# Five PSUM copies moved to ScalarE, and new orders for all engines, in the four tiles without tanh

**Trace summary.** How to read it: one execution, slowest core, us unless ns; L and a number is a source line. 1 busy time by engine, 2 the same in 40 slices (tenths; PEclk the granted TensorE clock), 3 DMA queues, 4 the chain that set the end, 5 groups by cost and what they waited for, 6 DMA issues and landing times.

```text
span 1463.6 us, 25616 instructions
## 1 busy us (share of the span) xinstructions
PE 1221.3 (83%) x8562; PEld 768.9 (53%) x8562; DVE 988.1 (68%) x2395; ACT 1033.4 (71%) x1750; POOL 204.2 (14%) x202
## 2 busy tenths in 40 slices
PE   5577777799888888988879888876679899899997
PEld 2356555454544445545445443331235567789996
DVE  3579998879999979999997998856541104511111
ACT  0223432499999979999979999999899996223331
POOL 1010111101011010110101102100330101322222
PEclk9578988799999989999998999887779999999998
DMA  6970000000000000000000000007223334466662
GB/s 211 347 219 1 0 0 0 0 1 4 1 4 3 0 12 1 2 2 0 2 6 7 3 1 3 3 1 298 101 74 122 97 105 124 146 186 177 177 181 66
DMA packets 49508, 98.41 MB, mean 67 GB/s; under 512 B 6920, under 2 KB 39304, under 8 KB 42760
## 3 DMA queue, kind: packets, MB, share of 16 engines
q1 hardware_dynamic: 40680, 88.17, 17.8%
q0 software_dynamic: 7152, 8.53, 3.4%
q10 hardware_dynamic: 1584, 0.53, 0.2%
HBM read 67.74 MB, written 30.28 MB: 67 GB/s over the span
## 4 chain that ended last, share of the span: by engine, by line
PE 34%; DVE 30%; ACT 22%; issue 9%; POOL 2%; DMA 1%; ACTq 1%; DVEq 0%; SPq 0%; POOLq 0%
ACT arena L681 18%; PE pa L1954 8%; PE pf L1974 7%; PE pr L1756 5%; PE pf L1701 2%; DVE arena L1120 2%; DVE arena L1133 2%; DVE arena L1078 2%; PE pf L1742 2%; DVE arena L942 2%; PE pf L1719 2%; DVE arena L1109 2%; PE pa L1645 1%; DVE arena L1082 1%; DVE arena L1135 1%
## 5 line engine op out<-in xcount | busy, mean ns | idle before, releaser
L681 ACT ACTIVATE arena<-arena 128x512 f32<-128x512 f32 x1248 | 775.8, 716 | 47.3 <-PE pr L1756 24.4
L1756 PE MATMUL pr<-arena 128*32 128x512 f32 x2496 | 354.0, 655 | 68.9 <-ACT arena L681 64.5
L1756 PEld LDWEIGHTS pr<-arena 128*32 128x32 f32 x2496 | 64.1, 113 | 245.0 <-ACT arena L681 170.2
L765 ACT ACTIVATE arena<-pa,arena 128x128 f32<-128x128 f32 x312 | 87.8, 377 | 137.2 <-PE pa L1954 136.7
L1954 PE MATMUL pa<-arena 128*128 128x128 f32 x1248 | 151.3, 280 | 12.6 <-ACT arena L765 8.8
L1954 PEld LDWEIGHTS pa<-arena 128*128 128x128 f32 x1248 | 148.8, 197 | 22.7 <-issue 16.7
L1974 PE MATMUL pf<-arena 128*128 x624 | 144.0, 383 | 0.7 <-issue 0.7
L1974 PEld LDWEIGHTS pf<-arena 128*128 128x128 f32 x624 | 116.4, 191 | 23.3 <-issue 7.7
L1495 DVE TENSOR_SCALAR arena<-arena 128x1 int32<-128x1 f32 x39 | 6.0, 154 | 149.4 <-PE pf L1941 149.4
L1509 DVE TENSOR_TENSOR arena<-pf,arena 128x256 f32<-128x256 f32 x39 | 16.6, 425 | 125.4 <-PE pf L1974 118.6
L587 POOL DMA_INDIRECT out<-arena x39 | 60.8, 1558 | 278.3 <-DVE arena L1511 263.2
(11 more groups left out here) (276 smaller groups left out, 1827.1 us busy)
## 6 DMA issues: line engine op xcount, KB each, us to landing
arena<-in_w SPq DMA_DIRECT2D x47, 1024.0 KB, 13.2
rows_d<-arena SPq DMA_DIRECT2D x1, 17028.0 KB, 60.9
arena<-rows_d SPq DMA_DIRECT2D x39, 132.0 KB
arena<-in_x SPq DMA_DIRECT2D x2, 1024.0 KB, 12.4
rho_d<-arena SPq DMA_DIRECT2D x64, 20.0 KB
arena<-rho_d SPq DMA_DIRECT2D x4, 320.0 KB, 3.4
arena<-in_mask SPq DMA_DIRECT2D x2, 616.0 KB, 9.8
arena<-in_w_up_t SPq DMA_DIRECT2D x1, 1024.0 KB, 9.8
```

The costliest lines, as they stand in the source:

```text
L681: nc.scalar.activation(ring[:, k % RING, :], feat_t[:, u, c, :], ACT.Tanh, bias=col).then_inc(h_ready, 1)
L765: v = nc.scalar.activation(hid_t[m % 2][:, n], hid_acc[:, n], ACT.Gelu_apprx_tanh, bias=bias_up[:, bass.ds(e * FC + f, 1)])
L1756: v = mm(pr[32 * j:32 * j + 32, :], window[:, c, 31 - r:63 - r], ring[:, kk % RING, :], start=r == 0 and c == 0, stop=last)
```

**Starting point.**

| what | value |
|---|---|
| median of three runs | 1467.82 us (1466.31 to 1468.27) |
| the profiled execution, its time / its span | 1465.36 us / 1463.6 us |
| TensorE busy | 1221.3 us, 83% of the span |
| VectorE busy | 988.1 us, 68% |
| ScalarE busy | 1033.4 us, 71% |
| chain that ended last, by engine | PE 34%, DVE 30%, ACT 22%, issue 9% |
| silu of the up product (L627), first and last start | 99.8 us, 241.1 us: 47.1 us per tile |

**Computes.**

```python
x = x + tanh(g_xattn[0]) * xattn0(layernorm(x), ctx)       # softmax attention, 16 heads
x = x + tanh(g_ffn[0])   * ffn0(layernorm(x))              # dense silu part + experts found by their keys
x = x + tanh(g_xattn[1]) * xattn1(layernorm(x), ctx)       # below
x = x + tanh(g_ffn[1])   * moe(layernorm(x))               # 8 experts, 2 for each row
# ffn0: sim = q . keys; the 8 best in x and y; the 8 best of their sums;
#       w = silu((h . down_embed) * softmax(scores)); sum of w * up_embed
# xattn1:
h = tanh(txt_proj[:, None] + feat_proj[:, :, None] + b)    # feat_proj = layernorm(x) @ W
rho = einsum('bftd,d->bft', h, w)
```

**Patch.** In `front_plain` five copies out of PSUM (`ffn_xn_t`, `att_att_t`, `att_xn_t`, `last_xn_t`, `ffn_feat`) are done by ScalarE, and the lists of all four engines are put in a new order. On TensorE the turn of the next tile's normed rows (`ffn_turn(j)`) stands after the first turn of the probabilities, the attention's `att_o` ahead of `ffn_down`, and the product with the keys ahead of `att_out`; `att_wo` comes after `ffn_out`, and the first scores of tile m ahead of the turn and the feature product of tile i. On ScalarE the silu of the up product stands between the two exponentials of the attention. `att_t` has words of its own in SBUF. `front_tanh` is unchanged.

```diff
--- before.py
+++ after.py
@@ -160,7 +160,7 @@
         prob_t = words(3 * 512).rearrange("p (k n) -> p k n", k=3)
         o_t = words(512).rearrange("p (q n) -> p q n", q=H // TQ)
         att = words(D)
-        att_t = a_xn_t
+        att_t = words(D).rearrange("p (c n) -> p c n", c=DC)
 
         n_xn = words(D)
         n_xn_t = words(D).rearrange("p (c n) -> p c n", c=DC)
@@ -538,8 +538,8 @@
             def front_plain(i):
                 j, m = i + 1, i + 3
                 rstd_f(j)
+                share_product(i)
                 rstd_a(m)
-                share_product(i)
                 rstd_n(i)
 
             def front_tanh(i, one=True, three=True):
@@ -668,6 +668,26 @@
                 act.wait_ge(w_turned, i * 2 + k + 1)
                 nc.scalar.copy(big2[:, 512 * k:512 * k + 512], pf[:, 0, :]).then_inc(w_t_ready, 1)
 
+            def ffn_xn_t(i):
+                act.wait_ge(f_turned, i + 1)
+                nc.scalar.copy(f_xn_t[:, :, :].rearrange("p c n -> p (c n)"), pa[:, 3, 0:D]).then_inc(f_xn_t_ready, 1)
+
+            def att_att_t(i):
+                act.wait_ge(att_turned, i + 1)
+                nc.scalar.copy(att_t[:, :, :].rearrange("p c n -> p (c n)"), pa[:, 1, 0:D]).then_inc(att_t_ready, 1)
+
+            def att_xn_t(i):
+                act.wait_ge(a_turned, i + 1)
+                nc.scalar.copy(a_xn_t[:, :, :].rearrange("p c n -> p (c n)"), pa[:, 0, 0:D]).then_inc(a_xn_t_ready, 1)
+
+            def last_xn_t(i):
+                act.wait_ge(n_turned, i + 1)
+                nc.scalar.copy(n_xn_t[:, :, :].rearrange("p c n -> p (c n)"), pf[:, 2, 0:D]).then_inc(n_xn_t_ready, 1)
+
+            def ffn_feat(i):
+                act.wait_ge(feat_made, i + 1)
+                nc.scalar.copy(feat_t[:, 0, :, bass.ds(i * P, P)], pf[:, 2, 0:D].rearrange("p (c n) -> p c n", c=DC)).then_inc(feat_done, 1)
+
             def ffn_pq(i):
                 act.wait_ge(pq_made, i + 1)
                 nc.scalar.copy(pq_t, pa[:, 3, :]).then_inc(pq_ready, 1)
@@ -681,23 +701,28 @@
                     nc.scalar.activation(ring[:, k % RING, :], feat_t[:, u, c, :], ACT.Tanh, bias=col).then_inc(h_ready, 1)
 
             def front_plain(i):
-                j, l = i + 1, i + 2
-                ffn_up_silu(i)
+                j, l, m = i + 1, i + 2, i + 3
                 ffn_exp(i)
                 att_exp(l, 0)
+                ffn_up_silu(i)
                 att_exp(l, 1)
                 att_prob_t(l, 0)
                 att_prob_t(l, 1)
                 att_prob_t(l, 2)
                 att_prob_t(l, 3)
                 att_prob_t(l, 4)
+                att_o(l)
                 ffn_last_silu(i)
-                att_o(l)
+                ffn_xn_t(j)
                 ffn_u_silu(i, 0)
                 ffn_u_silu(i, 1)
                 ffn_pq(j)
                 ffn_w_t(i, 0)
+                att_att_t(l)
                 ffn_w_t(i, 1)
+                att_xn_t(m)
+                last_xn_t(i)
+                ffn_feat(i)
 
             def front_tanh(i, tanh, two):
                 l = i + 2
@@ -1157,42 +1182,37 @@
                 dve.wait_ge(rho_out, n * 64 + 64)
                 nc.vector.tensor_copy(rho_rows, pr).then_inc(rho_ready, 1)
 
-            def front_plain(i, u):
+            def front_plain(i):
                 j, l, m = i + 1, i + 2, i + 3
                 ffn_norm(j)
-                att_norm(m)
                 att_shift(l, 0)
-                ffn_xn(j)
                 ffn_picked(i)
                 ffn_shares(i)
                 att_shift(l, 1)
                 ffn_columns(i)
+                ffn_xn(j)
                 ffn_gated(i)
                 ffn_weigh_last(i)
                 ffn_weigh(i, 0)
                 ffn_weigh(i, 1)
+                att_norm(m)
                 att_scale(l)
-                ffn_xn_t(j)
                 ffn_last_sum(i)
                 att_xn(m)
-                att_att_t(l)
                 ffn_sum(i, 0, True)
                 ffn_sum(i, 1)
-                att_add(l)
                 ffn_best(j)
                 ffn_grid(j)
                 ffn_shift(j)
                 ffn_limits(j)
+                ffn_row_hits(j)
                 ffn_add(i, True)
-                att_xn_t(m)
                 last_norm(i)
-                ffn_row_hits(j)
+                ffn_row_limits(j)
+                att_add(l)
+                att_q(m)
                 last_xn(i)
-                att_q(m)
-                last_xn_t(i)
-                ffn_row_limits(j)
                 ffn_row_least(j)
-                ffn_feat(i, u)
 
             def front_tanh(i, u, tanh, one, two, three):
                 j, l, m = i + 1, i + 2, i + 3
@@ -1304,7 +1324,7 @@
             ffn_row_limits(0)
             ffn_row_least(0)
             with dve.Fori(0, NTU) as i:
-                front_plain(i, 0)
+                front_plain(i)
             dve.wait_ge(zeroed, 16)
             for i0, n, u, it0, b2, b3 in FUSED:
                 with dve.Fori(0, n) as k:
@@ -1763,30 +1783,30 @@
                 att_scores(l, b2, 1)
                 ffn_g(i)
                 att_prob(l, 0)
+                ffn_turn(j)
                 att_prob(l, 1)
                 att_prob(l, 2)
                 att_prob(l, 3)
-                att_prob(l, 4)
                 att_pv(l, b2, 0)
                 att_pv(l, b2, 1)
+                att_prob(l, 4)
                 att_pv(l, b2, 2)
                 att_pv(l, b2, 3)
+                att_o(l)
                 ffn_down(i)
-                ffn_turn(j)
-                att_o(l)
-                att_out(l)
                 ffn_pq(j)
-                att_wo(l)
                 ffn_sims(j)
                 ffn_w(i, 0)
+                att_out(l)
                 att_turn(m)
                 ffn_w(i, 1)
                 ffn_out(i, 0)
                 ffn_out(i, 1)
+                att_wo(l)
                 att_q(m)
+                att_scores(m, b3, 0)
                 last_turn(i)
                 ffn_feat(i)
-                att_scores(m, b3, 0)
 
             def front_tanh(i, b2, b3, tanh):
                 j, l, m = i + 1, i + 2, i + 3
```

**Effect.** Run time went down by 0.81%.

The changed kernel takes 1455.82 us (median of three, 1453.03 to 1458.04) against 1467.82 us: a ratio of 0.9919, 95% interval 0.9901 to 0.9937, so 0.8% or 12 us faster.

A forecast was written before the change was run, and what follows sets the result against it. VectorE was taken to bound the four plain tiles, ScalarE the tanh stretch. Saving 3 us per tile, 12 over four, less about 5.6 given back at the first tanh, left some 6: 1467.8 - 6 = 1462 us, range 1456 to 1468.

The forecast's parts named there:

- VectorE sets the pace, five copies of 0.42 us leave it: In the four tiles without tanh VectorE is busy 43.12 of 47 us; moving the copies to ScalarE frees 2.1 us per tile.
- VectorE also waits at the tile's end for feature product and scores, and the new order removes that; a tile takes 44 to 44.5 us: At a plain tile's end, waits of 1.04 and 0.52 us mostly go; with the copies, 3 us less per tile, 12 over four.
- The fourth feature copy comes later in the new order, and 5.6 of 12 us are given back at the first tanh: Where the tanh stretch begins: the copy moves from 1.9 us before the next maximum's start to 3.7 after; tanh some 6 sooner.
- After that nothing is changed, and the shift reaches the end: From the first tanh on, the code is unchanged, so the 6 us gained arrive at the end: 1467.8 - 6 = 1462 us.
- The extra table load hides: On ScalarE in each plain tile, alternating exponentials and silu costs one more load of 1.28 us, which should hide in idle time.
- The way to the other side, a tile that saves under 1 us and a later feature copy, 1470 us: In plain tiles, the feature product delays TensorE's next up product, second scores and exponentials; copy 5.6 us later; slower had 0.12.

**Why the prediction was wrong: right in its mechanism, half in its size.**

The main cause of the 12 us. In a plain tile VectorE sets the pace. The change takes 1.9 to 2.3 us of work per tile off it and removes its wait for TensorE at the tile's end, so that three tiles became 10.3 us shorter. That wait had two roots: TensorE made turn and feature product ahead of the scores, and TensorE, idle there for 2.9 and then 1.6 us, had fallen to a granted clock of 0.50, so that turn, feature product and the two groups of the scores took 0.69, 2.08, 1.41 and 1.21 us instead of 0.38, 1.16, 0.80 and 0.70. Once the copies are on ScalarE, either remedy alone takes most of the wait away. The second tile, 47.35 us in the kernel before, with the copies on ScalarE (in brackets VectorE's wait for the scores at its end; one execution each):

| | tile ends at 0.50 | tile ends at 1.00 |
|---|---|---|
| old orders | 46.84 us (2.18) | 44.60 us (none) |
| new orders | 44.51 us (0.42) | 43.47 us (none) |

The full clock came to the old orders by products that nobody reads, put into TensorE's gap; with the new orders it came in some tile ends and not in others, in the changed kernel in three of four. So the new orders are worth 2.3 us at half clock and 1.1 us at full clock, and the clock 2.2 us with the old orders and 1.0 us with the new. The place of the scores matters at full clock too: with the new lists, but feature product ahead of the scores, VectorE waited 1.7 us for them at each of three tile ends at 1.00. The times agree: the copies alone made the kernel 0.34% faster, the unread products alone, with all else as in the kernel before, 0.48%, both together 0.84%, and the whole change 0.81%; the new orders with the copies left on VectorE made it 0.45% slower.

Point by point:

- *VectorE sets the pace, five copies of 0.42 us leave it.* Right: busy time fell from 43.47 to 41.56 us in a tile. But moved by themselves the copies shortened a tile by just 0.5 us once the pipeline ran (47.35 to 46.84), since VectorE then waited 2.18 us for the scores (0.52 before) and 0.57 us for ScalarE's silu (no wait before). So ScalarE's room was not quite free.
- *VectorE also waits at the tile's end for feature product and scores, and the new order removes that; a tile takes 44 to 44.5 us.* Right: the three tiles took 44.05, 44.51 and 43.46 us, 10.3 us less together where 9 were forecast. The wait went by the order, as forecast, and by a faster clock, which was not: that these pieces stood at half clock was in the kernel's rows (2.08 us for eight records) and was not seen.
- *The fourth feature copy comes later in the new order, and 5.6 of 12 us are given back at the first tanh.* This is the step that failed: the mechanism was right, its size was not. The forecast lined the pieces up with their half-clock durations. The copy had ended 1.9 us ahead of the start of the next maximum and was to end 3.7 us behind it; at full clock it ended 1.6 and 1.7 us behind it (first and third tile), and only in the tile that ended at 0.50 was it 3.4 us. By the full-clock lag the term is 1.9 + 1.6 = 3.5 us instead of 5.6, and the fourth tile did end at full clock. The last piece was to be 2.6 us longer than before and was 0.3 us longer, and the first tanh came 10.06 us sooner, not 6. With the feature product put first in that tile alone, the features came 0.7 us sooner after the rows they are made from, so the order as such cost little.
- *After that nothing is changed, and the shift reaches the end.* The shift did reach the end, and more came: in the two profiles the tanh stretch, whose code is the same, was another 2.56 us shorter (707.42 and 704.86 us from the first tanh to the copy of the sums in the twelfth step with tanh). One place can be read off: at the end of its first step ScalarE waited 2.65 us for TensorE's sums in the kernel before and 0.79 us in the changed one, behind scores of 1.41 and 0.80 us, half and full clock again. It is not shown that the change brings this: over all eight profiled kernels the stretch took between 704.86 and 707.71 us, and the kernel that began its tanh earliest took 707.33.
- *The extra table load hides.* Right by the trace: ScalarE has four loads of 1.28 us per tile instead of three, TensorE's expert product waits 0.3 to 1.4 us for the silu, and VectorE's first reader of that product does not wait.
- *The way to the other side, a tile that saves under 1 us and a later feature copy, 1470 us.* It did not happen here. With the copies left on VectorE the new orders did make the kernel slower, 1473.98 us with tiles of 49 us, but by another path: VectorE then waits 2.10 us for the turn and 2.29 us for the feature product before it can copy them.

The sum: 9 us of the three tiles were 10.3, minus 2.6 was minus 0.3, and 2.5 came in a stretch that was counted as unchanged, where the cause stays open; 6 became 12.

The timeline lines of ScalarE behind the fourth point, first of the kernel before, then of the changed one:

```profile
351.27 5.01 ACT L681 ACTIVATE arena<-arena 128x512 f32<-128x512 f32 x8 [2.65 <-PE pr L1756]
```

```profile
339.35 6.85 ACT L701 ACTIVATE arena<-arena 128x512 f32<-128x512 f32 x11 [0.79 <-PE pr L1776]
```

**What to carry to other kernels.**

When an engine waits for TensorE at the end of a stage, compare the durations of the same matmul form in other places first: if one takes nearly twice as long, the wait is partly the clock, and a duration read there must not be carried over into a schedule that leaves TensorE a smaller gap. Filling such a gap with products that nobody reads is a three-line experiment that prices the clock (here 7 us of 1467), and may be worth keeping. And work taken off the busiest engine pays only what does not come back as a wait: the same five copies, 1.8 us of VectorE's work, made a tile 0.5 us shorter where TensorE stood at half clock behind them and 1.0 us shorter where the gap was filled (45.64 to 44.60 us).

**What the runs showed of the hardware.**

A granted clock of 0.50 came behind TensorE gaps of 2.95 us (the changed kernel, second tile) and 4.37 us (the copies alone), and behind 2.92 us with 1.16 us of work and 1.64 us more (the kernel before). Behind gaps of 1.70 and 1.30 us (the changed kernel's first and fourth tile) and of 0.94 us behind the filler it was 1.00. The length of the gap alone does not tell: with the new orders and the copies on VectorE, the first scores behind a gap of 3.63 us (first tile) still took 0.80 us, and the pieces behind them slowed (feature product 2.08 us). The Trainium skill, in "TensorE: Matmul & The Clock Gate", section "Part 1: The HAM clock gate", puts it so: "the default state is throttled, and activity releases the throttle". The traces agree, since added work alone took the clock at the tile's end from 0.50 to 1.00.

A copy of 128x256 out of PSUM took 0.37 us on ScalarE and 0.42 us on VectorE, so the move itself was no dearer.
